# Delta layer: packed 64-row inverse over four groups in flight, a zero product behind each level product, and early loads for the last expert layer

## The edit

The inverse is built for the two 64-token blocks of each tile alone, packed in 64 columns (ZT is 128x64 per tile), by five levels; the block below the diagonal is applied in the solve (`t_blocks`, `t_cross`, `t_low`). The transpose of ZT moves from PE to DVE (`dve.transpose`, 32x32 blocks), which writes Z. The scaling by beta goes into the exponent of the decay. Heads of the second token tile lie in partitions 64 to 127 of qT and kT, so that kk and kq contract over 64 partitions. All engines' lists are placed anew over four groups in flight, with one zero product (`fill`) behind each of the ten level products. The output of all groups is summed in one PSUM bank, and added to the stream once. The zero products of the first group go. The weights of the last expert layer get their own memory, and SyncE issues all their loads in the attention layer ahead of it.

```diff
+class HeldWeights:
+    GROUPS = 6
...
+    def issue(self, sp):
+        for dst, src, sem in self.routing + self.transfers:
+            sp.dma_start(dst, src).then_inc(sem, 16)
+    def await_chunk(self, eng, j):
+        n = self.group_of[j]
+        eng.wait_ge(self.arrived[n], self.counts[n])
...
         @block.sync                       # causal_attention
         def _(sp):
+            if held:
+                held.issue(sp)
             sp.wait_ge(loaded, LOADED)
...
-LEVELS = [2, 4, 8, 16, 32, 64]
+BLOCK = 64
+LEVELS = [2, 4, 8, 16, 32]
...
     def pe_sums(self, pe):
-        self.core.keep_busy(pe, self.before_g, 14)
         pe.wait_ge(self.g_ready, 1)
...
-        self.core.keep_busy(pe, self.before_g, 14)
...
-    AT, PT, ZT = three("AT", [P, NV, P]), three("PT", [P, NV, P]), three("ZT", [P, NV, P])
-    Z = sb("Z", [P, NV, P // 2])
-    X = sb("X", [P, NV, P])
+    AT, PT, ZT = three("AT", [P, NV, P]), three("PT", [P, NV, P]), three("ZT", [P, NV, BLOCK])
+    Z = two("Z", [P, NV, BLOCK])
+    X = sb("X", [P, NV, BLOCK])
...
+        def fill(g, n):
+            for _ in range(n):
+                pe.matmul(out, core.blank[:, 0:P], core.blank[:], start=False, stop=False, skip_group_check=True)
...
-            for n in range(NV):
-                last = pe.matmul(tile_of(A, n, P), kT[g % 3][:, tok(n)], kT[g % 3][:, tok(n)], start=True, stop=True)
+            for m in range(GH):
+                for t, rows in enumerate((upper, lower)):
+                    last = pe.matmul(tile_of(A, t * GH + m, P), kT[g % 3][rows, tok(m)], kT[g % 3][rows, tok(m)],
+                                     start=True, stop=True)
...
-        def l_turn(g, q):
-            for n in half(q):
-                last = pe.transpose(tile_of(L, n, P), ZT[g % 3][:, n, :], core.ident[:])
-            last.then_inc(s["zr_ready"], 1)
...
+        def t_blocks(g, t):
+            values = rest if t else val[g % 3]
+            for m in range(GH):
+                for rows in (upper, lower):
+                    last = pe.matmul(part(SOLVE_BANK[t], m, rows), ZT[g % 3][rows, t * GH + m, :], values[rows, m, :],
+                                     start=m == 0, stop=rows is upper, skip_group_check=True)
+        def t_cross(g, t):
+            pe.wait_ge(s["top_sb"], solved(g, t))
+            for m in range(GH):
+                last = pe.matmul(part(SOLVE_BANK[t], m, upper), AT[g % 3][upper, t * GH + m, lower], write[upper, t * GH + m, :], ...)
+        def t_low(g, t):
+            pe.wait_ge(s["cross_sb"], solved(g, t))
+            for m in range(GH):
+                last = pe.matmul(part(SOLVE_BANK[t], m, lower), ZT[g % 3][lower, t * GH + m, :], solve[lower, m, :], ...)
...
+        def one_round(i):                # PE's list; each step is left out where its group isn't in 0 to 7
+            t_blocks(i - 2, 0); p_project(i, 0); t_cross(i - 2, 0)
+            l_x(i - 1, 0); fill(i - 1, 1); t_low(i - 2, 0); l_y(i - 1, 0); fill(i - 1, 1)
+            p_project(i, 1); t_state(i - 2)
+            l_x(i - 1, 1); fill(i - 1, 1); t_read(i - 2); l_y(i - 1, 1); fill(i - 1, 1)
+            t_blocks(i - 2, 1); a_transpose(i, 0); t_cross(i - 2, 1)
+            l_x(i - 1, 2); fill(i - 1, 1); t_low(i - 2, 1); l_y(i - 1, 2); fill(i - 1, 1)
+            t_out(i - 2); a_transpose(i, 1)
+            l_x(i - 1, 3); fill(i - 1, 1); a_gate(i); a_back(i); l_y(i - 1, 3); fill(i - 1, 1)
+            o_project(i - 3); a_late(i)
+            l_x(i - 1, 4); fill(i - 1, 1); a_kk(i); o_turn(i - 2); l_y(i - 1, 4); fill(i - 1, 1)
+            a_kq(i)
...
         def l_level(g, lv):              # DVE
             m = LEVELS[lv]
-            for q in range(2):
-                dve.wait_ge(s["y_ready"], level(g, lv, q))
-                dve.copy_predicated(pairs(ZT[g % 3][:, q * GH:(q + 1) * GH, :], m, 1), ...)
+            dve.wait_ge(s["y_ready"], level(g, lv))
+            dve.copy_predicated(pairs(ZT[g % 3][:], m, 1), packed(mask_of(1 + lv, NV), m), packed(yp, m)).then_inc(s["zt_ready"], 1)
+            if lv < NL - 1:
+                dve.wait_ge(s["zt_ready"], level(g, lv))
+                dve.transpose(flat(Z[g % 2][:]), flat(ZT[g % 3][:])).then_inc(s["z_ready"], 1)
...
-            for n in range(NV):          # o_gated: now a product on POOL (o_gate) and one on DVE
-                last = dve.scalar_tensor_tensor(o[:, n, :], o[:, n, :], oinv[:, 1, n:n + 1], silu_g[g % 3][:, n, :], ALU.mult, ALU.mult)
+            dve.tensor_tensor(o[g % 2][:], silu_g[g % 3][:], bc(oinv[:, 1, :], DV), ALU.mult).then_inc(s["gated_ready"], 1)
...
             elif layer == 6:
-                causal_attention(core, "bias", False, opening)
+                held = HeldWeights(core, ctx.enter_context(Stage(core, "m7w")), "ffn7", plan_of_16(), "router7", 16)
+                causal_attention(core, "bias", False, opening, held)
```

More of the change, by code:

```diff
@@ L387, in feed_forward @@
         loads = []
-        if router:
+        if held:
+            route_in = held.route_in
+        elif router:
             loads = [(w_router[:], core.d[router].rearrange("(k p) e -> p k e", p=P), route_in),
@@ L457, in _ @@
                     sp.dma_start(dst, src).then_inc(sem, 16)
-            for j in range(max(0, chunks - depth), chunks):
-                await_down(sp, j)
+            if not held:
+                for j in range(max(0, chunks - depth), chunks):
+                    await_down(sp, j)
         @block.tensor
@@ L1390, in dve_inputs, with pool_series @@
         dve.tensor_tensor(v[:], u[:], v[:], ALU.mult).then_inc(self.v_ready, 1)
[L1391 to L1397, removed]
+    def pool_series(self, pool):
+        z, v, sq, poly = self.z, self.v, self.sq, self.minus_sp
+        chain = Chain(pool, self.series_s)
         pool.wait_ge(self.v_ready, 1)
@@ L1446, in delta_heads @@
     tab, cT, minus_cT, pick = tables.tab, tables.cT, tables.minus_cT, tables.pick
-    w = sb("w", [P, KC * GW + 2 * PARTS3 * TAPS])
+    two = lambda name, shape: [sb(f"{name}{e}", shape) for e in range(2)]
+    three = lambda name, shape: [sb(f"{name}{e}", shape) for e in range(3)]
+    w = two("w", [P, KC * GW + 2 * PARTS3 * TAPS])
     w_parts = [sb(f"w_{part}", [P, KC * GW], F32R) for part in "hl"]
@@ L1656, in l_y @@
-        def l_y(g, lv):
-            for q in range(2):
-                pe.wait_ge(s["xs_ready"], level(g, lv, q))
-                for n in half(q):
-                    for ev, od, packed_ev in tiles_of(lv):
-                        zt = ZT[g % 3][od, n:n + 1, od]
-                        last = pe.matmul(halves(q)[ev, n % GH, packed_ev], X[od, n, ev],
-                                         pairs(zt, LEVELS[lv], 1)[:, 0] if ev == od else zt[:, 0], start=True, stop=True)
-                last.then_inc(s["y_ready"], 1)
@@ L1666, in l_next @@
-        def l_next(g, lv):
-            for q in range(2):
-                pe.wait_ge(s["zt_ready"], level(g, lv, q))
-                l_turn(g, q)
-        part = lambda bank, m, rows=P: T[0:rows, bank, m * DV:(m + 1) * DV]
-        def t_zv(g):
-            pe.wait_ge(s["zt_ready"], level(g, NL - 1, 0))
-            at("val_ready", g)
-            if g:
-                pe.wait_ge(s["yt_sb"], g)
-            for m in range(GH):
-                last = pe.matmul(part(1, m), ZT[g % 3][:, m, :], val[g % 3][:, m, :], start=True, stop=True)
-            last.then_inc(s["zv_ready"], 1)
+            if not live(g):
+                return
@@ new lines, in l_x @@
+            m = LEVELS[lv]
+            pe.wait_ge(s["z_ready"], level(g, lv))
+            for n in range(NV):
+                for ev, od in tiles_of(lv):
+                    last = pe.matmul(xp[od, n, :], AT[g % 3][ev, n, od], pairs(Z[g % 2][ev, n:n + 1, :], m, 0)[:, 0],
+                                     start=True, stop=True)
+            last.then_inc(s["x_ready"], 1)
+        def l_y(g, lv):
+            if not live(g):
+                return
+            m = LEVELS[lv]
+            pe.wait_ge(s["xs_ready"], level(g, lv))
+            for n in range(NV):
+                for ev, od in tiles_of(lv):
+                    last = pe.matmul(yp[ev, n, :], X[od, n, 0:ev.stop - ev.start],
+                                     pairs(ZT[g % 3][od, n:n + 1, :], m, 1)[:, 0], start=True, stop=True)
+            last.then_inc(s["y_ready"], 1)
@@ L1694, in t_read @@
                 for m in range(GH):
-                    last = pe.matmul(part(bank, m), src[:, tok(GH + m)], state[:, m, :], start=True, stop=True)
+                    last = pe.matmul(part(bank, m), src[lower, tok(m)], state[lower, m, :], start=True, stop=True)
             last.then_inc(s["ks_ready"], 1)
-        def t_zrest(g):
-            pe.wait_ge(s["zt_ready"], level(g, NL - 1, 1))
-            at("rest_ready", g)
-            for m in range(GH):
-                last = pe.matmul(part(0, m), ZT[g % 3][:, GH + m, :], rest[:, m, :], start=True, stop=True)
-            last.then_inc(s["zrest_ready"], 1)
-        def t_out(g):
```

(176 more changed lines are left out.)

765 lines of the change are left out of this document (359 added, 406 removed).

## What the kernel has to compute

```python
h = rmsnorm(x, rms1_w)
q, k, v = (short_conv(h @ W, conv_w).reshape(b, t, H, -1) for W, conv_w in ...)   # 4 taps, silu
q, k = l2norm(q), l2norm(k)
g = -jnp.exp(A_log) * jax.nn.softplus(h @ Wa + dt_bias)
beta = jax.nn.sigmoid(h @ Wb)
def step(S, inp):                       # over the 256 tokens of a batch
    qt, kt, vt, gt, bt = inp
    S = S * jnp.exp(gt)[..., None, None]
    mem = jnp.einsum('bhk,bhkv->bhv', kt, S)
    delta = (vt - mem) * bt[..., None]
    S = S + jnp.einsum('bhk,bhv->bhkv', kt, delta)
    return S, jnp.einsum('bhk,bhkv->bhv', qt * scale, S)
...
o = rmsnorm(o, gnorm_w) * jax.nn.silu(h @ Wg)
h2 = x + o.reshape(b, t, VD) @ Wo
```

## The kernel as it stood

| | before |
|---|---|
| time, median of 3 runs (lowest to highest) | 869.34 us (868.64 to 869.75) |
| the profiled execution's own time | 867.4 us |
| its span on the slowest core | 865.6 us |
| PE busy | 779.1 us (90%) |
| PE weight load busy | 654.6 us (76%) |
| DVE busy | 534.1 us (62%) |
| ACT busy | 385.6 us (45%) |
| POOL busy | 120.6 us (14%) |
| moved by DMA | 60.94 MB |
| delta heads | about 153 to 551 us of the span |
| feed-forward of the last layer | about 803 to 860 us of the span |

### Its profile

The page is one execution under the profiler, slowest core; times in us unless marked ns, Lnnn a source line. Parts: engine busy times, 40 slices in busy tenths (PEclk is TensorE's granted clock), DMA queues, the critical chain, the costliest instruction groups (busy, mean ns, idle before and its releaser), DMA issues. The chain is left out here.

```text
span 865.6 us, 18524 instructions; the slowest of 8 cores (854.9 to 865.6 us)
## 1 busy us (share of the span) xinstructions
PE 779.1 (90%) x7528; PEld 654.6 (76%) x7528; DVE 534.1 (62%) x1226; ACT 385.6 (45%) x856; POOL 120.6 (14%) x125
## 2 busy tenths in 40 slices
PE   7988998789999999999999996688989999788697
PEld 3766995468889898989898885464469999657386
DVE  1746997635475757575757643356367888656144
ACT  2534662545454555545454431333146766334132
POOL 1000001552322222222222000000000000010000
PEclk9987999897999999999999988788899999999699
DMA  2005760301010101010100000310046666200772
GB/s 46 2 1 147 162 163 27 125 7 57 2 57 20 57 20 57 20 57 20 57 20 2 20 3 19 109 60 1 30 147 174 193 184 182 67 24 1 195 210 72
DMA packets 54415, 60.94 MB, mean 70 GB/s; under 512 B 8389, under 2 KB 43834, under 8 KB 54202
## 3 DMA queue, kind: packets, MB, share of 16 engines
q1 hardware_dynamic: 54330, 59.75, 23.9%
HBM read 59.61 MB, written 0.13 MB: 69 GB/s over the span
## 5 line engine op out<-in xcount | busy, mean ns | idle before, releaser
L97 PE MATMUL psum<-blank 128*128 128x512 bf16 x374 | 112.4, 437 | 18.2 <-PEq L102 6.8
L97 PEld LDWEIGHTS psum<-blank 128*128 128x128 bf16 x374 | 38.9, 110 | 70.8 <-issue 41.7
L1849 ACT COPY dh_Z<-psum 128x256 f32<-128x256 f32 x96 | 35.2, 373 | 114.8 <-PE psum L1628 112.3
L2036 DVE SCALAR_TENSOR_TENSOR dh_conv<-psum,dh_w,dh_conv 128x255 f32<-128x255 f32 (+2 forms) x144 | 60.0, 473 | 25.8 <-ACT dh_conv L1811 25.2
L272 POOL TENSOR_TENSOR b_rstd<-b_ve,minus_half 128x2 f32<-128x2 f32 (+1 forms) x18 | 12.6, 699 | 431.6 <-DVE b_ve L222 429.8
L478 PE MATMUL psum<-m_x_h,m_w_h 128*128 128x256 f32 x308 | 64.7, 292 | 2.3 <-DVE m_w_l L563 2.3
L478 PE MATMUL psum<-m_x_l,m_w_h 128*128 128x256 f32 x308 | 63.9, 290 | 0.0
L478 PE MATMUL psum<-m_x_h,m_w_l 128*128 128x256 f32 x308 | 63.5, 289 | 0.0
L547 ACT ACTIVATE m_silu<-psum 128x256 f32<-128x256 f32 (+1 forms) x104 | 37.0, 355 | 55.3 <-PE psum L478 55.2
L2094 DVE COPY_PREDICATED dh_ZT<-dh_masks,psum 128x256 f32<-128x256 int32 x96 | 43.3, 490 | 25.7 <-PE psum L1662 24.2
L1628 PE MATMUL psum<-ident,dh_ZT 128*128 128x128 f32 x384 | 53.9, 286 | 3.2 <-DVE dh_ZT L2094 3.0
(11 more groups left out here) (416 smaller groups left out, 1797.3 us busy)
## 6 DMA issues: line engine op xcount, KB each, us to landing
m_w<-in_ffn SPq DMA_DIRECT2D x50, 384.0 KB, 3.6
m_w_all<-in_ffn SPq DMA_DIRECT2D x50, 256.0 KB, 4.4
dh_w<-in_w_head SPq DMA_DIRECT2D x8, 780.0 KB, 4.5
m_w_down<-in_ffn SPq DMA_DIRECT2D x38, 128.0 KB, 4.0
dh_w_gate<-in_w_gatehead SPq DMA_DIRECT2D x8, 384.0 KB, 5.1
dh_w_out<-in_w_ohead SPq DMA_DIRECT2D x8, 384.0 KB, 3.1
df_w<-in_ffn SPq DMA_DIRECT2D x6, 384.0 KB, 5.9
m_w_down<-in_ffn SPq DMA_DIRECT2D x32, 64.0 KB, 3.4
```

The costliest lines, as they stand in the source:

```text
L97: pe.matmul(bank, self.blank[:, 0:P], self.blank[:], start=True, stop=True)
L1849: act.copy(packed(Z[:, q * GH:(q + 1) * GH, :], m), pairs(L[:, q, :].rearrange("p (n c) -> p n c", n=GH), m, 0)).then_inc(s["z_ready"], 1)
L2036: last = dve.scalar_tensor_tensor(out, src, tap_of(m, c, TAPS - 1 - back), out, ALU.mult, ALU.add)
```

## Forecast, written ahead of the run

PE was taken to set the pace, busy 42.2 of 43.3 us in a steady round. Gains and losses summed as 29 + 4 + 8 - 3 - 1 + 7 = 44 us, so 869.3 - 44 = 825 us, range 809 to 846 us.

## Timing with the edit

The kernel now needs 2.9% less time.

| | before | after |
|---|---|---|
| time, median (lowest to highest, runs) | 868.99 us (866.37 to 869.75, 4) | 846.37 us (841.11 to 886.91, 4) |
| ratio of after to before | | 0.9705, 95% interval 0.9663 to 0.9747 |
| the profiled execution's own time | 867.4 us | 841.11 us |
| its span on the slowest core | 865.6 us | 839.2 us |
| PE busy | 779.1 us (90%) | 755.2 us (90%) |

By the ratio the kernel takes 0.9705 x 868.99 = 843.4 us, 25.6 us less than before; its undisturbed times are 841.11 to 845.50 us. 44 us less had been forecast.

What follows compares the result with a forecast made beforehand.

Steps and rivals of the forecast that it cites:

- The steady round at full clock: Delta heads: PE's removed and added products and waits take a steady round from 43.3 us to 38.5 us.
- the six sets of transposes: Steady round on PE: six sets of eight transposes of ZT, about 1.04 us each, leave, 6.3 us removed.
- the solve in three steps: Steady round on PE: solving by 64-row blocks in three dependent steps adds perhaps 0.6 us per token tile, 1.3 us.
- the waits of PE for other engines: Steady round: each level passes through an ACT copy, DVE copy and DVE transpose in turn; 1.6 us of waits added.
- The ten zero products: Steady round on PE: ten added zero products at 0.23 us each cost 2.3 us.
- the two 64-row sets: Steady round on PE: kk and kq, contracting over 64 rows in alternating array halves, save 1.5 us.
- the way to a slower kernel: Steady rounds: tighter dependent steps idle PE, lower clock for a third of each round, about 51 us, near 890 us; slower 0.04.
- the first group: Start of the delta layer: loses its fillers and part of its clock, 3 us lost.
- The first level round: First level round of the delta heads: 4 us gained.
- the last level round: Last level round of the delta heads: bound by its chain, 8 us gained.
- the tail: Tail of the delta layer: gets longer solves, 1 us lost.
- the gap between normed_T and the router product: Last feed-forward: with weights sent a layer earlier, the wait before the router product goes, 7 us gained.

## Review

### Why the prediction had the steady round right and the time 18 us too short

**The steady round at full clock: right, partly by luck.** The forecast was 38.5 us from 43.3, by taking the prices of the removed and added products from PE's timeline. At full clock it measured 38.4 us on every core. Single terms were off in ways that cancel: the six sets of transposes freed 5.8 us, from start to start, where 6.3 had been taken; the solve in three steps costs about 2.3 us more a round than one set did (blocks 0.8, cross 0.7, low 0.6 us for each token tile, against 0.97), where 1.3 had been put down; the waits of PE for other engines are 0.9 us, less than the 1.1 us before, where 1.6 us had been added. The ten zero products cost some 2.4 us (2.3 forecast; worked out from the rounds without them, none of which ran wholly at full clock), and the two 64-row sets saved 1.6 us (1.5).

**The clock: wrong, and this is the main cause of the difference.** The forecast priced all six full rounds at a granted clock of 1.00, because the kernel before showed 1.00 in them, and kept a falling clock only for the way to a slower kernel, with 4% for it. The clock did fall inside the steady rounds: 23.9 us at half clock on the median core in five rounds (none before), 10.8 us of time there, and 109 us over the whole delta layer on the slowest core, whose layer took 390.1 us against 377.6 on the median one. That this is the main cause is shown: three zero products put where PE idled 0.86 us for DVE's transpose, ahead of the level-1 products, took the changed kernel's ratio to the kernel before from 0.9705 (0.9663 to 0.9747) to 0.9527 (0.9435 to 0.9618), 15.5 us, and left no half clock in the five rounds on seven of eight cores. The median became 824.65 us; the forecast had put the changed kernel at 825 us. The delta layer of the median core went from 377.6 to 364.9 us by it, 34 us less than before, where 37 had been forecast. The same three products at the end of the round gave 846.05 us, with drops still in seven cores of eight (13.7 us of half clock on the median core). Without the ten zero products of the change, half clock in the five rounds doubled to 51.2 us, and the kernel took 847.2 us at its best against 841.1 us with them. So the drops are no limit on dense work: more work for PE at the right place removed nearly all of them.

The price that the forecast gave for the way to a slower kernel was not worked out well either: at half clock for a third of the round's time, 38.5 us of work take 46 us, and 51 us only if a third of the work is done at half clock; six such rounds would have ended at 902 us, not near 890.

The Trainium skill, "TensorE: Matmul & The Clock Gate", section "HAM oscillation — how this bites in real kernels", lays such drops to idle gaps between bursts of matmuls. The trace agrees that the drops of the changed kernel follow a gap, but PE was 97% busy here and the gap 0.86 us in 38.4, and it is not the whole cause. With the gap filled, one core of eight still fell for 17 us, at the same place of the round. With the gap as it was and three zero products at the end of the round, there was less half clock, 13.7 us in place of 23.9. So the work around the gap has a part too; products of 64x64 tiles and over 64 rows stand there. How much is the gap's part and how much theirs is open: without the ten zero products the gap grew to 1.1 us, and with twice as many, when no core fell in the five rounds, it shrank to 0.43 us.

**How a wait of 0.86 us in a round comes to cost 15 us.** The time is that of the slowest of eight cores. Each drop costs 3 to 9 us, and the cores draw different numbers of them; the maximum takes the unlucky one. PE's waits were 1.1 us a round before, more than now, and cost no clock, so that a sum of waits would not have told; but they lay in three places, the longest of 0.55 us. What had also gone from the list between the two kernels were 48 full-array transposes a round. Whether these or the shorter single waits had held the clock up is not shown, as no run put the transposes back; that zero products hold it, in the gap above all, is shown.

**First group, last rounds and tail: near in their sums, not in their parts.** The forecast had 3 us lost in the first group for its missing fillers, 4 us won in the first level round, 4.8 in the full round behind it, and then 8 us won in the last level round less 1 us in the tail. The stretch up to the third decay, 5.8 us by the first three, became 5.6 us shorter on the median core. Its first group lost 1.7 us (36.2 us from 34.5), and not for the fillers: with 14 of them put back the clock between 150 and 187 us rose by 0.05 on the median core, and the first group still took 36.1 us. What did change is that the chain on POOL which makes g takes 12.3 us in place of 8.9, its tables being twice as wide, and g comes 3.7 us later; the forecast had no term for it, and that it is the cause was not tried. The first level round won 2.1 us (31.3 from 33.4, with 10.2 us at half clock) and the round behind it 5.1. The last rounds and the tail gained 4.6 us, not 7, and on the slowest core they lost 8, with two stretches of 20 and more us at half clock. Why the median core fell short there was not taken apart; in the last group the solve is a chain of three steps with nothing to place between them.

**The last layer: right in its cause, a little small.** 7 us were forecast for the gap between normed_T and the router product. The gap shrank from 7.7 to 0.9 us, and the layer from 56.5 to 46.4 us on the median core; with the loads issued as before it took 54.7 us. The other 1.8 us of it were not taken apart.

**What stays open.** Whether the idle time by itself, with full-array work around it, would bring the clock down was not tried, nor whether the transposes, put back on PE, would hold it up. Nor was an earlier transpose on DVE, which would close the gap without zero products.

### What to carry to other kernels

When a change takes full-array work off a PE that is 97% busy, price the new round twice: once at full clock, and once with the granted clock of a stretch that looks like what is left. Look for the one place in the round where PE waits between small products; here three zero products in it were free and won 15 us, while the same three elsewhere won nothing. With eight cores, count a random drop by the worst core, not by the mean.

### What the runs showed of the hardware

- The granted clock of TensorE fell from full to half (2.4 to 1.2 GHz) for 7 to 21 us at a time in rounds that keep PE busy 37.6 of 38.4 us at full clock, always from the same place in the round on all eight cores, but not in every round.
- With PE busy 38.3 of 38.4 us, seven of eight cores held 1.00 through five rounds in a row, and the eighth fell to half once, for 17 us. The Trainium skill, "TensorE: Matmul & The Clock Gate", section "Seeing it yourself", tells of a limiter that takes a die to 13/16 of the clock when three or more of its cores run dense matmuls. No trace here shows that level; in all eight the clock of every stretch is at full or at half.
- 16 fp32 products over 64 partitions, alternating between the upper and the lower half of the array, took 1.16 us, against 1.95 us for 16 over 128.
